# Moving roundings of x, of hidden and of the output between VectorE, ScalarE and GpSimd in a one-core block kernel

## The chip, the core and the metric

The kernel runs on one core of one Trainium2 chip, as one launch. The metric is the device time in microseconds. In the profile, PE is TensorE, DVE is VectorE, ACT is ScalarE, POOL is GpSimd and SP is SyncE; L510 is line 510 of the kernel.

## The reference

A transformer block: 49 image patches and 77 text tokens per sequence, 16 sequences, 192 channels (126 x 16 = 2016 rows). After the embedding and a neighborhood attention (not touched by the change) comes a feed-forward layer whose operands are rounded to 8 bits, cut here to what matters:

```python
cs = 2.0 ** round_ln(global_max_x ** 0.5 / max_weight ** 0.5)
xq = fq_act_asym(x / cs)                       # 0..255, one scale and zero point for the whole tensor
h  = gelu(xq @ fq_weight(w1 * cs).T + b1)      # 768 hidden channels
hq = fq_act_sym(h)                             # -128..127, one scale for the whole tensor
out = fq_act_asym(hq @ fq_weight(w2).T + b2)   # scale and zero point need the extremes of the whole result

def fq_act_asym(x):
    scale = max((max(x.max(), 0) - min(x.min(), 0)) / 255, 1e-8)
    zp = round(-min(x.min(), 0) / scale)
    return (clip(round(x / scale) + zp, 0, 255) - zp) * scale
result = h1 + out                              # h1: what went into the layer norm ahead of this layer
```

Each of the three scales needs an extreme of a whole tensor, so the stages can't overlap across them: x is rounded when its extremes are known, hidden when all gelus are done, the output when all pairs are out of the second product.

## The kernel before

Every engine has its own instruction stream, written out by hand, with semaphores between them; an engine works through its stream strictly in order. The part that the change touches is the feed-forward layer.

**First product.** x stands transposed in `xt`, 96 partitions (half the channels), c = 0 and 1 for the halves, 2016 columns in four pieces of 512, 512, 512 and 480. Rounding one half of one piece is one instruction that writes fp16 (`xq`), `xt * xsc`, then the minimum with a cap: the scale holds a factor of 2^-24, so that fp16 rounds to whole steps by itself. GpSimd does seven of the eight (L510), VectorE the second half of piece 0 (L1207). VectorE then rounds the weights `w1qt` in three parts, `round_w1(0)` to `round_w1(2)` (L1215), two instructions each. TensorE works through fifteen `UNITS` of (chunk k of 128 hidden channels, columns): m = 0 to 3 are chunks 0 and 1 on pieces 0 and 1, m = 4 to 7 are chunks 2 to 5 on both of these pieces, m = 8 to 14 are all chunks on pieces 2 and 3 (L787). m = 0, 1 and 4 wait for parts of the weights; the units of chunk 0 wait for the pieces. Four pairs of banks hold results, and ScalarE takes each unit out with one gelu (L931) into `hidden`. VectorE follows with nine maxima over hidden (L1224): over m = 0 and 1, 2 and 3, and so on up to 10 and 11, then 12, 13 and 14 alone.

**Second product.** Once the scale of hidden is found (L1236 to L1240), hidden is rounded to fp16 (`hq`) in five column cuts of 256, 256, 512, 512 and 480. For each cut, `ROUND_H` tells how many of the six chunks GpSimd (L523), VectorE (L1244) and ScalarE (L937) take. GpSimd first rounds the bias into three bf16 parts (`b2_split`, L514, L516, L518), with two steps of VectorE between (L1247, L1251); its chunks of hidden stand behind that in its stream. TensorE makes eight pairs of tiles, each 12 matmuls (L817) and a bias matmul (L802). VectorE takes each pair out of PSUM, scales it and keeps its maximum (`take_y`, L1255), and makes minima over several pairs (`minimum`, L1260).

**Output.** From the extremes VectorE works out the scale, its inverse, the zero point and `yback`, minus zero point times scale (L1284 to L1290). The 16 tiles of the output go in six groups of 2, 3, 3, 3, 3 and 2 tiles (`STORES`). A group is rounded to uint8 with its zero point (`round_y`: groups 0 to 3 by VectorE, L1294; groups 4 and 5 by ScalarE, L945). ScalarE adds `yback` to h1 of all six groups (L943), in the order of `SCALAR_OUTPUT`, and VectorE computes the result, rounded times scale plus shifted h1 (L1303). SyncE stores each group when its result is done (L552, L554).

Of the kernel before, what the change touches and what calls it, by code (L numbers as in the profile page):

```python
# [74 lines left out]

STORES = [(0, 2), (2, 5), (5, 8), (8, 11), (11, 14), (14, 16)]
# [83 lines left out]
def build(nc, patches, patch_last, wp, rowvecs, txt, ids, hid, rpb, w1, w1t, w2, out):  # L160
    with ExitStack() as ctx:
        def sb(name, shape, dt=F32):
            return ctx.enter_context(nc.sbuf_tensor(name, shape, dt))

        def sem(name):
            return ctx.enter_context(nc.semaphore(name))
# [14 lines left out]
        def view(arena, start, shape, rows=128):  # L181
# [113 lines left out]
        ymaxs = sb("ymaxs", [128, NPAIR + 1])  # L295
        ymins = sb("ymins", [128, NPIECE + 2])
        yext = sb("yext", [128, 2])
        ysc = sb("ysc", [128, 8])
        yu = arena_e[:, 0:QTILES * EMB // 4].bitcast(U8).rearrange("p (b c) -> p b c", b=QTILES)
        res = view(arena_c, 0, [QTILES, EMB])  # L300
# [23 lines left out]
            sem(n) for n in ("hmax_done", "hscale_step", "hq_by_vector", "hq_by_scalar", "hq_by_pool"))  # L324
        y_taken, yext_done, yscale_step, yu_by_vector, res_done = (
            sem(n) for n in ("y_taken", "yext_done", "yscale_step", "yu_by_vector", "res_done"))
# [4 lines left out]
        xln_by_scalar, h1_by_scalar, xt_saved, cs_sqrt, x_scaled, gscale_done, gelu_done, yu_by_scalar, h1_shifted = (  # L331
            sem(n) for n in ("xln_by_scalar", "h1_by_scalar", "xt_saved", "cs_sqrt", "x_scaled", "gscale_done", "gelu_done", "yu_by_scalar", "h1_shifted"))

# [66 lines left out]
        def piece(n):  # L400
            return slice(PIECE * n, min(PIECE * (n + 1), TOKENS))
# [9 lines left out]
        def _(pool):  # L411
# [114 lines left out]
        def _(sp):  # L526
# [19 lines left out]
            sp.dma_start(w1_sb[:, :], w1).then_inc(ld_w1, 16)  # L546
            for g, (first, last) in enumerate(STORES):
# [7 lines left out]
            sp.wait_ge(stored, 16 * (len(STORES) + 1))  # L555

        @block.tensor
        def _(pe):
# [216 lines left out]
            for m, (k, first, last) in enumerate(UNITS):  # L775
                if m in (0, 1, 4):
                    pe.wait_ge(w1q_done, 2 * (min(k, 2) + 1))
                bank = 2 * (m % 4)
                if m >= 4:
                    pe.wait_ge(gelu_done, m - 3)  # L780
                for at in range(first, last, PIECE):
                    if k == 0:
                        pe.wait_ge(x_by_vector, 1)
                        pe.wait_ge(x_by_pool, 2 * (at // PIECE) + 1)
                    end = min(at + PIECE, last)
                    for c in range(2):
                        mm = pe.matmul(PS[:, bank + (at - first) // PIECE, 0:end - at], w1qt[:, c, 128 * k:128 * (k + 1)], xq[:, c, at:end], start=(c == 0), stop=(c == 1))  # L787
                mm.then_inc(hid_ready, 1)
# [16 lines left out]
            for j in range(NPAIR):  # L805
# [19 lines left out]
        def _(act):  # L825
# [114 lines left out]
            for kind, g in SCALAR_OUTPUT:  # L940
                tiles = slice(*STORES[g])
                if kind == "shift":
                    act.activation(h1[:, tiles, :], h1[:, tiles, :], ACT.Identity, bias=ysc[:, 4:5]).then_inc(h1_shifted, 1)  # L943
                else:
                    act.activation(yu[:, tiles, :], y[:, tiles, :], ACT.Identity, scale=ysc[:, 1:2], bias=ysc[:, 3:4]).then_inc(yu_by_scalar, 1)  # L945

        @block.vector
        def _(dve):
# [267 lines left out]

            for part in range(3):
                round_w1(part)

# [41 lines left out]

            for n in range(1, NPIECE):
                take_y(2 * (n - 1))
                take_y(2 * (n - 1) + 1)
                minimum(n - 1, 2 * n - 2, 2 * n)
            take_y(NPAIR - 2)
            minimum(NPIECE - 1, NPAIR - 2, NPAIR - 1)
            take_y(NPAIR - 1)
            minimum(NPIECE, NPAIR - 1, NPAIR)

# [20 lines left out]

            def round_y(g):
                tiles = slice(*STORES[g])
                dve.tensor_scalar(yu[:, tiles, :], y[:, tiles, :], yinv, yzero, ALU.mult, ALU.add).then_inc(yu_by_vector, 1)  # L1294

            def result(g):
                tiles = slice(*STORES[g])
                if g in ROUNDED_BY_SCALAR:
                    dve.wait_ge(yu_by_scalar, ROUNDED_BY_SCALAR.index(g) + 1)
                else:  # L1300
                    dve.wait_ge(yu_by_vector, g + 1)
                dve.wait_ge(h1_shifted, g + 1)
                dve.scalar_tensor_tensor(out=res[:, tiles, :].rearrange("p b c -> p (b c)"), in0=yu[:, tiles, :].rearrange("p b c -> p (b c)"), scalar=yscale,  # L1303
                                         in1=h1[:, tiles, :].rearrange("p b c -> p (b c)"), op0=ALU.mult, op1=ALU.add).then_inc(res_done, 1)
# [101 lines left out]
```

## Time and profile before

| | us |
|---|---|
| median of 3 runs | 152.15 |
| their range | 152.06 to 153.72 |
| the profiled execution | 152.15 |
| its span, first to last instruction | 150.4 |

The span's busy shares are PE 81%, DVE 78%, ACT 58% and POOL 45%. The stages that the change touches lie in the last third: the rounding of x and the first product from about 100 to 124 us, the second product to about 139, the output to the end. Shares over the whole span say little here, as each stage has another engine that ends last; the views by time are read instead. An idle time in a row is that of the engine just before the instruction, with what ended it.

### The profile page before, as it was taken

Reading aid. Unit: us, or ns where it says so; the run is one execution under the profiler, and the core shown is the slowest. Engines: PE = TensorE matmul, PEld = TensorE weight load, DVE = VectorE, ACT = ScalarE, POOL = GpSimd, SP = SyncE. Lnnn points to the kernel's source line nnn. Section 1 sums busy time; section 2 is a strip of 40 time slices with the busy share of each in tenths; the row PEclk is TensorE's granted clock in tenths of the full one; section 3 lists DMA queues with packets and bytes.
Section 4 is the critical chain, followed back from the end, with each engine's and each line's share of the span. In section 5 each row is a group of like instructions: output and inputs, shape, how many; then the busy total and the mean of one; then the engine's idle time right before and its main releaser. Section 6 shows DMA issues by size and latency. Waiting matters only on the chain.

```text
span 150.4 us, 3502 instructions
## 1 busy us (share of the span) xinstructions
PE 121.7 (81%) x1203; PEld 89.9 (60%) x1203; DVE 117.1 (78%) x448; ACT 86.8 (58%) x246; POOL 66.9 (45%) x99
## 2 busy tenths in 40 slices
PE   7979997799999799979999779876696989695100
PEld 7868984344967566647776558764232478694100
DVE  3029989986587998998888689887458797899793
ACT  3001411594447999978999657423477945910390
POOL 5003482300000557999999984039994003920000
PEclk9999999999999999999999999999969999999955
DMA  4799993000000000000000000000000000000047
GB/s 155 255 354 395 247 272 130 0 0 0 4 0 0 2 4 2 4 0 7 0 9 0 4 0 0 7 0 0 0 0 0 0 0 4 0 0 0 0 145 267
DMA packets 4468, 8.52 MB, mean 57 GB/s; under 512 B 507, under 2 KB 2651, under 8 KB 4452
## 3 DMA queue, kind: packets, MB, share of 16 engines
q1 hardware_dynamic: 4308, 7.73, 16.2%
q10 hardware_dynamic: 144, 0.59, 1.0%
q8 instruction: 9, 0.15, 0.4%
q14 instruction: 7, 0.06, 0.1%
HBM read 6.77 MB, written 1.55 MB: 55 GB/s over the span
## 4 chain that ended last, share of the span: by engine, by line
POOL 30%; PE 27%; DVE 23%; ACT 6%; DMA 5%; issue 5%; DVEq 1%; SPq 1%; ACTq 0%; POOLq 0%
POOL arena_h L510 10%; POOL arena_b L466 8%; POOL xln L471 7%; PE PS L577 5%; DMA arena_a<-in_patches 5%; DVE hmaxs L1224 4%; PE PS L817 3%; PE PS L669 3%; PE PS L662 3%; POOL rstd L479 3%; PE PS L657 2%; ACT arena_f L943 2%; PE PS L699 2%; PE PS L726 2%; ACT arena_a L931 2%
## 5 line engine op out<-in xcount | busy, mean ns | idle before, releaser
L466 POOL TENSOR_TENSOR arena_b<-arena_b,rden 128x512 f32<-128x512 f32 x16 | 16.7, 1042 | 23.3 <-DVE rden L1082 23.3
L876 ACT ACTIVATE arena_b<-arena_a,negmax 128x128 f32<-128x128 f32 x64 | 25.0, 395 | 1.2 <-DVE negmax L1070 1.2
L563 PE MATMUL PS<-ones 128*128 128x128 f32 x142 | 20.5, 298 | 1.5 <-POOL spread L424 1.1
L563 PEld LDWEIGHTS PS<-ones 128*128 128x128 f32 x142 | 18.7, 209 | 2.6 <-POOL spread L424 1.1
L1224 DVE TENSOR_REDUCE hmaxs<-arena_a 128x1 f32<-128x1024 f32 (+5 forms) x9 | 13.6, 1550 | 6.0 <-ACT arena_a L931 6.0
L931 ACT ACTIVATE arena_a<-PS,w_sb,gscale 128x512 f32<-128x512 f32 (+3 forms) x15 | 14.3, 1025 | 6.2 <-PE PS L787 6.2
L510 POOL TENSOR_SCALAR arena_h<-arena_c,xsc,xs 96x512 f16<-96x512 f32 (+1 forms) x7 | 14.4, 2059 | 6.8 <-DVE xs L1198 6.8
L1070 DVE CUSTOM_DVE_ANT_0 arena_a<-PS,arena_g 128x128 f32<-128x128 f32 x64 | 14.9, 286 | 2.9 <-PE PS L699 2.0
L577 PE MATMUL PS<-wp_sb,arena_a 128*128 128x192 f32 (+1 forms) x84 | 15.3, 332 | 1.3 <-DMA arena_a<-in_patches 1.1
L787 PE MATMUL PS<-arena_h,w1qt 96*128 96x512 f16 (+1 forms) x48 | 12.4, 418 | 3.9 <-POOL arena_h L510 3.9
L577 PEld LDWEIGHTS PS<-wp_sb,arena_a 128*128 128x128 f32 (+1 forms) x84 | 12.8, 179 | 2.8 <-DMA arena_a<-in_patches 1.4
L840 ACT ACTIVATE std<-mv,eps_ln 128x1 f32<-128x1 f32 (+2 forms) x8 | 2.4, 296 | 20.6 <-DVE mv L954 20.6
L876 ACT ACTIVATION_READ_ACCUMULATOR arena_b<-arena_a,negmax 128x1 f32 x64 | 12.5, 195 | 0.0
L454 POOL TENSOR_TENSOR arena_d<-htok,arena_e 128x192 f32<-128x192 f32 (+1 forms) x7 | 5.3, 761 | 15.4 <-DVE arena_e L960 15.4
L726 PE MATMUL PS<-ident,arena_b 128*128 128x128 f32 x64 | 10.1, 280 | 2.1 <-POOL arena_b L466 2.1
L787 PEld LDWEIGHTS PS<-arena_h,w1qt 96*128 96x128 f16 x48 | 5.0, 106 | 10.9 <-issue 7.0
L883 ACT ACTIVATE arena_e<-PS 128x512 f32<-128x512 f32 x16 | 9.4, 586 | 3.4 <-PE PS L726 3.4
L471 POOL TENSOR_SCALAR xln<-arena_f,mv,rstd 128x192 f32<-128x192 f32 x10 | 10.6, 1062 | 0.5
L699 PE MATMUL PS<-arena_a 24*64 24x128 f32 x256 | 10.4, 279 | 0.0
L943 ACT ACTIVATE arena_f<-arena_f,ysc 128x576 f32<-128x576 f32 (+1 forms) x6 | 4.0, 709 | 9.6 <-DVE ysc L1290 9.6
L817 PE MATMUL PS<-w2qt,arena_b 128*128 128x192 f16 x96 | 9.2, 246 | 0.0
L731 PE MATMUL PS<-wout,ot 128*128 128x192 f32 x32 | 9.2, 369 | 0.0
(205 smaller groups left out, 268.1 us busy)
## 6 DMA issues: line engine op xcount, KB each, us to landing
arena_a<-in_patches SPq DMA_DIRECT2D x6, 384.0 KB, 8.2
out<-arena_c SPq DMA_DIRECT2D x4, 288.0 KB, 2.2
w_sb<-in_w SPq DMA_DIRECT2D x1, 579.0 KB, 16.9
wp_sb<-in_wp ACTq DMA_DIRECT2D x1, 576.0 KB, 4.8
arena_f<-in_w SPq DMA_DIRECT2D x1, 576.0 KB, 12.7
arena_g<-in_w1t SPq DMA_DIRECT2D x1, 576.0 KB, 14.6
hid_sb<-in_hid SPq DMA_DIRECT2D x1, 545.5 KB, 9.4
arena_b<-in_ids SPq DMA_DIRECT2D x1, 385.0 KB, 11.1
```

The lines of the kernel that those rows point to most:

```text
L466: pool.tensor_tensor(prob[:, i % 3, :, :], prob[:, i % 3, :, :], rden[:, i % 2, :].rearrange("p (n a) -> p n a", a=1).to_broadcast([128, 4 ...
L471: pool.tensor_scalar(xln[:, n % 4, :], h1[:, n, :], mv2[:, n, 0:1], rstd2[:, n:n + 1], ALU.subtract, ALU.mult).then_inc(xln_ready, 1)
L510: pool.tensor_scalar(xq[:, c, piece(n)], xt[:, c, piece(n)], xsc[:, c:c + 1], xs[0:HALF, 3:4], ALU.mult, ALU.min).then_inc(x_by_pool, 1)
L563: pe.matmul(PS[:, bank, 0:128], ones[:, :], ones[:, :], start=True, stop=True)
L577: mm = pe.matmul(PS[0:r, bank, 0:EMB], patch_sb[:, at + r * k:at + r * (k + 1)], wp_sb[:, k, :], start=(k == 0), stop=(k == PK - 1))
L699: mm = pe.matmul(scores_of(i, 2 * (h // 2) + s)[64 * (h % 2):64 * (h % 2 + 1)], qt[rows, t0:t0 + SUB_W, :].rearrange("p t b -> p (t b)"), ...
L787: mm = pe.matmul(PS[:, bank + (at - first) // PIECE, 0:end - at], w1qt[:, c, 128 * k:128 * (k + 1)], xq[:, c, at:end], start=(c == 0), sto ...
L817: pe.matmul(PS[:, 2 + j % 6, EMB * n:EMB * (n + 1)], hq[:, k, at:at + TILE], w2qt[:, k, :], start=(n == 0 and k == 0), stop=False, skip_gr ...
L876: act.activation(prob[:, i % 3, n, :], biased[:, i % 2, n, :], ACT.Exp, bias=negmax[:, i % 2, n:n + 1], scale=-1.0, accum_out=sums[:, i % ...
L931: act.activation(hidden[:, k, first:last], PS[:, 2 * (m % 4):2 * (m % 4) + 2, :].rearrange("p n t -> p (n t)")[:, 0:last - first], ACT.Gel ...
L1070: dve.tensor_tensor_reduce(biased[:, i % 2, n, :], scores_of(i, n), rpb_sb[:, pattern(2 * i + n % 2), n // 2, :], -1.0, 3.0e38, ALU.add, A ...
L1224: dve.tensor_reduce(hmaxs[:, n:n + 1], hidden[:, k:k + last - first, at:end], AX.XY, ALU.max, apply_absolute_value=True).then_inc(hmax_don ...
```

## The change

The rounding of x: the two halves of piece 1 go from GpSimd to VectorE, which does them between `round_w1(1)` and `round_w1(2)`. The rounding of hidden: GpSimd takes one chunk of cut 2 from VectorE, three instead of two of cut 3, two instead of three of cut 4, and ScalarE's shares follow. The bias of the first pair is added after the matmuls of the second pair. The minima are over pairs 0 to 2, 3 to 5, 6 and 7 in place of 0 and 1, 2 and 3, 4 and 5, 6, 7. The output: groups 0 to 2 are rounded by VectorE to fp16, with the 2^-24 in the scale and a cap, without a zero point, and added to h1 as it is; groups 3 to 5 are rounded by ScalarE to uint8, with two constants (scale and zero point) that ScalarE computes itself, and only their h1 is shifted. The step that made the zero point on VectorE is gone from the chain of scales; `yback` is computed behind VectorE's third rounding, with a small step for the other scale. The rounded groups stand in other arenas.

```diff
-ROUNDED_BY_SCALAR = [4, 5]
-SCALAR_OUTPUT = [("shift", 0), ("shift", 1), ("shift", 2), ("round", 4), ("shift", 3), ("round", 5), ("shift", 4), ("shift", 5)]
+GROUPS = [(0, 2), (2, 5), (5, 8), (8, 11), (11, 14), (14, 16)]
+ROUNDED_BY_VECTOR, ROUNDED_BY_SCALAR = (0, 1, 2), (3, 4, 5)
...
+MINIMA = [(0, 3), (3, 6), (6, 7), (7, 8)]
-ROUND_H = [(0, 3, 3), (0, 3, 3), (0, 3, 3), (2, 0, 4), (3, 0, 3)]
+ROUND_H = [(0, 3, 3), (0, 3, 3), (1, 2, 3), (3, 0, 3), (2, 0, 4)]
...
             pool.wait_ge(scale_step, 10)
-            for n in range(NPIECE):
+            for n in (0, 2, 3):
                 for c in range(2 if n else 1):
...
                     if k == 0:
-                        pe.wait_ge(x_by_vector, 1)
-                        pe.wait_ge(x_by_pool, 2 * (at // PIECE) + 1)
+                        pe.wait_ge(x_by_vector, 1 if at == 0 else 3)
+                        pe.wait_ge(x_by_pool, max(2 * (at // PIECE) - 1, 1))
...
-                if m >= 3:
+                if m >= 2:
                     pe.wait_ge(hq_by_pool, sum(part[0] for part in ROUND_H[0:m + 1]))
...
-                add_bias(j)
+                if j == 1:
+                    add_bias(0)
+                if j:
+                    add_bias(j)
...
+            act.wait_ge(yscale_step, 6)
+            act.activation(ysc[:, 8:9], ysc[:, 1:2], ACT.Copy, scale=UNIT).then_inc(yconst_done, 1)
+            act.wait_ge(yscale_step, 7)
+            act.activation(ysc[:, 9:10], ysc[:, 2:3], ACT.Copy, scale=UNIT, bias=-MAGIC).then_inc(yconst_done, 1)
+            act.wait_ge(yconst_done, 2)
+            def round_y(g):
+                act.activation(yu[:, tiles, :], y[:, tiles, :], ACT.Identity, scale=ysc[:, 8:9], bias=ysc[:, 9:10]).then_inc(yu_by_scalar, 1)
+            def shift_h1(g):
+                act.activation(h1[:, tiles, :], h1[:, tiles, :], ACT.Identity, bias=ysc[:, 10:11]).then_inc(h1_shifted, 1)
+            round_y(ROUNDED_BY_SCALAR[0])
             act.wait_ge(yscale_step, 9)
+            shift_h1(ROUNDED_BY_SCALAR[0])
+            for g in ROUNDED_BY_SCALAR[1:]:
+                round_y(g)
+                shift_h1(g)
...
-            for part in range(3):
-                round_w1(part)
+            round_w1(0)
+            round_w1(1)
+            for c in range(2):
+                dve.tensor_scalar(xq[:, c, piece(1)], xt[:, c, piece(1)], xsc[:, c:c + 1], xcap[0:HALF, :], ALU.mult, ALU.min).then_inc(x_by_vector, 1)
+            round_w1(2)
...
-            dve.wait_ge(yscale_step, y_step(dve.tensor_scalar(yzp, ylow, yinv, MAGIC, ALU.mult, ALU.add)))
-            dve.wait_ge(yscale_step, y_step(dve.tensor_scalar(yzero, yzp, MAGIC, None, ALU.subtract)))
-            y_step(dve.scalar_tensor_tensor(out=yback, in0=yzero, scalar=-1.0, in1=yscale, op0=ALU.mult, op1=ALU.mult))
+            dve.wait_ge(yscale_step, y_step(dve.tensor_scalar(yzp, ylow, yinv, MAGIC / UNIT, ALU.mult, ALU.add)))
+            dve.wait_ge(yscale_step, y_step(dve.tensor_scalar(ycap, yzp, -1.0, (MAGIC + 255.0) / UNIT, ALU.mult, ALU.add)))
...
-                dve.tensor_scalar(yu[:, tiles, :], y[:, tiles, :], yinv, yzero, ALU.mult, ALU.add).then_inc(yu_by_vector, 1)
+                dve.tensor_scalar(yr[:, tiles, :], y[:, tiles, :], yinv, ycap, ALU.mult, ALU.min).then_inc(y_rounded, 1)
...
             round_y(0)
             round_y(1)
             result(0)
             round_y(2)
+            dve.wait_ge(yconst_done, 2)
+            y_step(dve.scalar_tensor_tensor(out=yback, in0=ysc[:, 9:10], scalar=-1.0 / UNIT, in1=yscale, op0=ALU.mult, op1=ALU.mult))
+            y_step(dve.tensor_scalar(yunit, yscale, 1.0 / UNIT, None, ALU.mult))
             result(1)
-            round_y(3)
-            for g in range(2, len(STORES)):
+            result(2)
+            dve.wait_ge(yscale_step, 10)
+            for g in ROUNDED_BY_SCALAR:
                 result(g)
```

## Rows read from the trace of the kernel before

**Rows 1.** The chain that ended last, by time: start us, us, what

```profile
100.02 14.36 POOL arena_h L510 x7
...
117.40 6.61 DVE hmaxs L1224 x5
```

**Rows 2.** Timeline, GpSimd in the first product: start us, us, engine line, shapes, idle before

```profile
100.02 2.23 POOL L510 TENSOR_SCALAR arena_h<-arena_c,xsc,xs 96x512 f16<-96x512 f32 x1 [6.76 <-DVE xs L1198]
102.25 2.06 POOL L510 TENSOR_SCALAR arena_h<-arena_c,xsc,xs 96x512 f16<-96x512 f32 x1
...
112.41 1.96 POOL L510 TENSOR_SCALAR arena_h<-arena_c,xsc,xs 96x480 f16<-96x480 f32 x1
```

**Rows 3.** Timeline, VectorE's rounding of x and round_w1(2)

```profile
101.27 0.52 DVE L1207 TENSOR_SCALAR arena_h<-arena_c,xsc,xs 96x512 f16<-96x512 f32 x1
...
103.00 1.40 DVE L1215 SCALAR_TENSOR_TENSOR w1qt<-arena_g,small,PS 96x512 f16<-96x512 f32 x2
```

**Rows 4.** Timeline, ScalarE's gelus in the first product

```profile
103.72 0.78 ACT L931 ACTIVATE arena_a<-PS,w_sb,gscale 128x512 f32<-128x512 f32 x1 [2.25 <-PE PS L787]
104.39 0.77 ACT L931 ACTIVATE arena_a<-PS,w_sb,gscale 128x512 f32<-128x512 f32 x1
...
111.85 1.20 ACT L931 ACTIVATE arena_a<-PS,w_sb,gscale 128x1024 f32<-128x1024 f32 x1 [0.50 <-PE PS L787]
112.96 1.20 ACT L931 ACTIVATE arena_a<-PS,w_sb,gscale 128x1024 f32<-128x1024 f32 x1
115.12 1.18 ACT L931 ACTIVATE arena_a<-PS,w_sb,gscale 128x992 f32<-128x992 f32 x1 [0.97 <-PE PS L787]
```

**Rows 5.** Busy time by stretch: us, length, busy by engine, granted clock, DMA

```profile
104.05:106.50 2.45, 0.00 (x0) 0.02 (x1) 1.57 (x2) 1.11 (x2) 2.45 (x3) 1.00 0.00 0
108.70:111.40 2.70, 2.70 (x8) 0.98 (x7) 1.16 (x2) 2.19 (x2) 2.70 (x2) 0.50 0.00 0
112.95:114.50 1.55, 0.16 (x1) 0.01 (x1) 1.03 (x2) 1.20 (x2) 1.42 (x1) 1.00 0.00 0
114.50:119.50 5.00, 4.75 (x22) 2.07 (x22) 4.07 (x2) 4.38 (x5) 0.00 (x0) 1.00 0.00 0
```

**Rows 6.** Timeline, second product: bias, pairs, GpSimd's first chunk, take_y and minima

```profile
126.82 0.75 DVE L1244 TENSOR_SCALAR arena_b<-arena_a,hs 128x768 f16<-128x768 f32 x1
...
129.02 0.34 PE L802 MATMUL PS<-b_split,part_sel 128*128 128x384 bf16 x1 [1.21 <-POOL b_split L518]
...
129.06 0.69 POOL L523 TENSOR_SCALAR arena_b<-arena_a,hs 128x512 f16<-128x512 f32 x1
...
130.34 1.15 PE L817 MATMUL PS<-w2qt,arena_b 128*128 128x192 f16 x12
...
135.16 0.62 DVE L1255 CUSTOM_DVE_ANT_0 arena_d<-PS,w2row,hs 128x384 f32<-128x384 f32 x1 [0.16 <-PE PS L802]
...
135.81 0.95 DVE L1260 TENSOR_REDUCE ymins<-arena_d 128x1 f32<-128x768 f32 x1
...
138.46 0.55 DVE L1260 TENSOR_REDUCE ymins<-arena_d 128x1 f32<-128x384 f32 x1
```

**Rows 7.** The chain that ended last, in the output

```profile
141.48 0.17 DVE ysc L1290
...
143.62 0.76 ACT arena_e L945
144.38 0.67 ACT arena_f L943
145.05 0.60 ACT arena_e L945
```

**Rows 8.** Timeline, VectorE in the output

```profile
142.97 0.58 DVE L1294 TENSOR_SCALAR arena_e<-arena_d,ysc 128x576 uint8<-128x576 f32 x1
...
143.46 0.81 DVE L1303 SCALAR_TENSOR_TENSOR arena_c<-arena_e,ysc,arena_f 128x576 f32<-128x576 uint8 x1
...
147.15 0.61 DVE L1303 SCALAR_TENSOR_TENSOR arena_c<-arena_e,ysc,arena_f 128x384 f32<-128x384 uint8 x1
```

More of the change, by code:

```diff
@@ L295, in build @@
         ymaxs = sb("ymaxs", [128, NPAIR + 1])
-        ymins = sb("ymins", [128, NPIECE + 2])
+        ymins = sb("ymins", [128, len(MINIMA) + 1])
         yext = sb("yext", [128, 2])
-        ysc = sb("ysc", [128, 8])
-        yu = arena_e[:, 0:QTILES * EMB // 4].bitcast(U8).rearrange("p (b c) -> p b c", b=QTILES)
+        ysc = sb("ysc", [128, 12])
+        yu = arena_b[:, 0:QTILES * EMB // 4].bitcast(U8).rearrange("p (b c) -> p b c", b=QTILES)
+        yr = arena_e[:, 0:QTILES * EMB // 2].bitcast(FP16).rearrange("p (b c) -> p b c", b=QTILES)
         res = view(arena_c, 0, [QTILES, EMB])
@@ L324, in build @@
             sem(n) for n in ("hmax_done", "hscale_step", "hq_by_vector", "hq_by_scalar", "hq_by_pool"))
-        y_taken, yext_done, yscale_step, yu_by_vector, res_done = (
-            sem(n) for n in ("y_taken", "yext_done", "yscale_step", "yu_by_vector", "res_done"))
+        y_taken, yext_done, yscale_step, y_rounded, res_done = (
+            sem(n) for n in ("y_taken", "yext_done", "yscale_step", "y_rounded", "res_done"))
         wout_done, std_ready, lnt_taken, g_done, spread_by_scalar = (
@@ L330, in build @@
         p_ready, pt_taken, ot_saved = (sem(n) for n in ("p_ready", "pt_taken", "ot_saved"))
-        xln_by_scalar, h1_by_scalar, xt_saved, cs_sqrt, x_scaled, gscale_done, gelu_done, yu_by_scalar, h1_shifted = (
-            sem(n) for n in ("xln_by_scalar", "h1_by_scalar", "xt_saved", "cs_sqrt", "x_scaled", "gscale_done", "gelu_done", "yu_by_scalar", "h1_shifted"))
+        xln_by_scalar, h1_by_scalar, xt_saved, cs_sqrt, x_scaled, gscale_done, gelu_done, yu_by_scalar, yconst_done, h1_shifted = (
+            sem(n) for n in ("xln_by_scalar", "h1_by_scalar", "xt_saved", "cs_sqrt", "x_scaled", "gscale_done", "gelu_done", "yu_by_scalar", "yconst_done", "h1_shifted"))
         block = ctx.enter_context(nc.Block())
@@ L546, in _ @@
             sp.dma_start(w1_sb[:, :], w1).then_inc(ld_w1, 16)
-            for g, (first, last) in enumerate(STORES):
+            for g, (first, last) in enumerate(GROUPS):
                 sp.wait_ge(res_done, g + 1)
@@ L937, in _ @@
                 act.activation(hq[:, chunks, slice(*CUTS[m])], hidden[:, chunks, slice(*CUTS[m])], ACT.Copy, scale=hs[:, 4:5]).then_inc(hq_by_scalar, 1)
-            act.wait_ge(yscale_step, 9)
[L940 to L945, printed above, removed]
+            act.wait_ge(yscale_step, 6)
[4 more added lines that the diff above has]
+            def round_y(g):
+                tiles = slice(*GROUPS[g])
+                act.activation(yu[:, tiles, :], y[:, tiles, :], ACT.Identity, scale=ysc[:, 8:9], bias=ysc[:, 9:10]).then_inc(yu_by_scalar, 1)
+            def shift_h1(g):
+                tiles = slice(*GROUPS[g])
+                act.activation(h1[:, tiles, :], h1[:, tiles, :], ACT.Identity, bias=ysc[:, 10:11]).then_inc(h1_shifted, 1)
+            round_y(ROUNDED_BY_SCALAR[0])
+            act.wait_ge(yscale_step, 9)
+            shift_h1(ROUNDED_BY_SCALAR[0])
+            for g in ROUNDED_BY_SCALAR[1:]:
+                round_y(g)
+                shift_h1(g)
         @block.vector
@@ L1260, in minimum @@
                 dve.tensor_reduce(ymins[:, n:n + 1], y[:, 2 * first:2 * last, :], AX.XY, ALU.min).then_inc(yext_done, 1)
[L1262 to L1269, printed above, removed]
+            for n, (first, last) in enumerate(MINIMA):
+                for j in range(first, last):
+                    take_y(j)
+                minimum(n, first, last)
             ystep = [0]
@@ L1279, in _ @@
             y_step(dve.tensor_reduce(yext[:, 0:1], ymaxs[:, :], AX.X, ALU.max))
-            dve.wait_ge(yext_done, NPIECE + 1)
+            dve.wait_ge(yext_done, len(MINIMA))
             y_step(dve.tensor_reduce(yext[:, 1:2], ymins[:, :], AX.X, ALU.min, negate=True))
             dve.wait_ge(ext_ready, 2)
-            yscale, yinv, yzp, yzero, yback, ymax, ylow, yspan = (ysc[:, k:k + 1] for k in range(8))
+            yscale, yinv, yzp, ycap, ymax, ylow, yspan, yback, yunit = (ysc[:, k:k + 1] for k in (0, 1, 2, 3, 5, 6, 7, 10, 11))
@@ L1296, in result @@
             def result(g):
-                tiles = slice(*STORES[g])
+                tiles = slice(*GROUPS[g])
                 if g in ROUNDED_BY_SCALAR:
                     dve.wait_ge(yu_by_scalar, ROUNDED_BY_SCALAR.index(g) + 1)
-                else:
-                    dve.wait_ge(yu_by_vector, g + 1)
-                dve.wait_ge(h1_shifted, g + 1)
-                dve.scalar_tensor_tensor(out=res[:, tiles, :].rearrange("p b c -> p (b c)"), in0=yu[:, tiles, :].rearrange("p b c -> p (b c)"), scalar=yscale,
+                    dve.wait_ge(h1_shifted, ROUNDED_BY_SCALAR.index(g) + 1)
+                    rounded, scale = yu, yunit
+                else:
+                    dve.wait_ge(y_rounded, g + 1)
+                    rounded, scale = yr, yscale
@@ L1304, in result @@
+                dve.scalar_tensor_tensor(out=res[:, tiles, :].rearrange("p b c -> p (b c)"), in0=rounded[:, tiles, :].rearrange("p b c -> p (b c)"), scalar=scale,
                                          in1=h1[:, tiles, :].rearrange("p b c -> p (b c)"), op0=ALU.mult, op1=ALU.add).then_inc(res_done, 1)
```

9 lines of the change are left out of this document (4 added, 5 removed).

## Prediction

> **What bounds the kernel now.** I read the page first, for the chain that ended last: it names GpSimd's line 510, the rounding of x, ahead of every other line. Then I read that chain in order of time. From 100.02 to 114.38 us it is nothing but seven of these roundings, 14.36 us; from 117.40 VectorE's maxima run 6.61 us without a gap [rows 1]; between them stands a gelu that starts at 115.12 [rows 4]. So the stage between 100 and 124 us hangs on GpSimd. ScalarE's gelus have gaps in this stage that matmuls end ([rows 4]: 0.50 and 0.97 us), and the matmuls wait for GpSimd. From 124 us the scale of hidden is found, and the second product follows. From there the views that matter are the timeline around the late bias [rows 6] and, for the output, the chain and the timeline of its last 9 us [rows 7, 8]. In the output the chain runs on ScalarE: shift, round, shift, round, shift [rows 7].
>
> The sum is made against the profiled execution: 152.15 us, which is also the median of the three runs; its span is 150.4 us, and 1.75 us lie around it.
>
> **Part one, the second piece of x.** GpSimd keeps five of its seven operations, VectorE takes two. On GpSimd an operation of 96x512 takes 2.06 us (the first, 2.23) and one of 96x480 1.96 [rows 2]. Five of them from 100.02: 2.23 + 2 x 2.06 + 2 x 1.96 = 10.27, so they end at 110.3 instead of 114.38. On VectorE the same operation, same shape, took 0.52 us [rows 3], and it ran from 101.27 to 101.79, wholly inside GpSimd's first operation.
>
> What do the two operations push back? On VectorE, behind them, round_w1(2), which before ran from 103.00 to 104.40 [rows 3]. It moves by at most 2 x 0.52 = 1.04, to 105.4. Waiting for it is the fifth unit of the first product (chunk 2, m = 4); waiting for the piece itself is the third unit (m = 2), which gets it at 104.05 instead of 106.4, right behind the second unit. ScalarE starts at 103.72 as before and needs 104.39 - 103.72 = 0.67 us from one short gelu to the next [rows 4], so four short ones end their turn at 106.4. The fifth unit's matmuls start at 105.5 and need 4 x 0.216 = 0.86 us (22 in 4.75 us at full clock [rows 5]), so its gelu starts at about 106.5. Long gelus follow each other in 112.96 - 111.85 = 1.11 us [rows 4]; four of them: the ninth unit (m = 8) could start its gelu at 110.9.
>
> The ninth unit also needs GpSimd's last piece. Before, its gelu came 115.12 - 114.38 = 0.74 us after GpSimd's end; now that gives 111.0. So the two conditions are within 0.1 us of each other; the bound passes from GpSimd to ScalarE almost exactly. One thing is unknown: GpSimd's first operation was 0.17 us longer than the others, and it is the one that overlapped VectorE's operation. If the overlap is the reason, two more overlaps cost 0.34. Bounds for the ninth gelu: 111.0 and 111.4; nothing sets them apart, so I take the middle, 111.2. Before it was 115.12: 3.9 us gained (3.7 to 4.1). VectorE has to keep up: the last five maxima take 6.61 us for 5952 columns [rows 1], so maxima 0 to 3, 6144 columns, take 6.8 us. From 105.4, and with what they wait for ScalarE, VectorE is free by about 113.2, when the tenth gelu ends (111.2 + 2 x 1.1 = 113.4). From there the 6.61 us follow as before and shift whole.
>
> On contention the Trainium skill speaks against this step: SBUF — State Buffer, section "Who interferes with whom", states that VectorE in a two-port mode and GpSimd lock a shared pair of ports for a whole instruction, and that the one that issues second fully blocks. The trace disagrees for VectorE's operation of 0.52 us, which started and ended inside GpSimd's 2.23 us. What the rule would do here is the second rival below.
>
> **Part two, the first pair's bias and the roundings of hidden.** Before, the first pair's matmuls are done before the bias row exists, and TensorE idles 1.21 us until 129.02, when GpSimd's third split is there [rows 6]. Now pair 1 runs in that gap (one pair is 1.15 us, and VectorE's rounding for it ended at 126.82 + 0.75 = 127.57 [rows 6]). Two biases follow at 129.02, and pair 2 could start at about 129.36 instead of 130.34. But ROUND_H now gives GpSimd one chunk of cut 2, which pairs 2 and 3 need; GpSimd takes chunks only behind the split, and its first chunk ran from 129.06 to 129.75 [rows 6]. With 0.1 for the hand-over pair 2 starts at 129.85: 0.49 gained, not 0.98. Later chunks do not bind: GpSimd needs six by 0.67 each, the fourth at 131.8 for pair 4 (132.2), the sixth at 133.1 for pair 6 (134.5). VectorE has one chunk less in cut 2, ScalarE ends as before (32 columns fewer).
>
> From there VectorE decides. Before, take_y(5) started at 135.16, released by TensorE, and the last minimum ended at 139.01: 3.85 us [rows 6]. Now take_y(5) starts 0.49 earlier, but behind it stands a minimum over three pairs. For two pairs it took 0.95 and for one 0.55 [rows 6], so for three about 1.35: 0.40 longer. Net gain 0.49 - 0.40 = 0.1. The regrouping saves one minimum in all, but puts the heavy one where VectorE is already the bound. Bounds: if GpSimd's chunk were free, 0.98 - 0.40 = 0.5 gained; if the chunk or the minimum come out 0.2 to 0.3 longer, 0.2 lost.
>
> **Part three, the output.** The scale chain loses one step of VectorE ahead of the first rounding (two are removed, one is added); the removed last one took 0.17 [rows 7], and nothing of the first rounding waited for it, so I count half. Gain 0.08. The roundings write fp16 in place of uint8; the fp16 operation of 512 elements took 0.52 [rows 3], which fits 0.58 for 576 of uint8 [rows 8], so I cost the type at nothing. VectorE then does three roundings and two small steps (0.17 each, [rows 7]) instead of four roundings. Half the shifts of h1 go.
>
> ScalarE computes two constants of one column as soon as yinv and yzp are there, just ahead of 141.48, and rounds group 3, 0.76 [rows 7]: done by 142.8, even if the constants take 0.3 each. Its shift of group 3 waits for yback, which VectorE issues behind its third rounding: that ended at 142.97 + 0.58 = 143.55 [rows 8], now 143.47, so yback is there at about 143.6. That wait hides the constants. What waits behind it on ScalarE is the whole rest: 0.67 + 0.76 + 0.67 + 0.60 [rows 7] and a shift of the last, smaller group at some 0.6 = 3.3 us, end 146.9. VectorE's results 1 to 4 (four of at most 0.81 [rows 8] from 143.65) end at 146.9 too. The last result takes 0.61 and ends at 147.5; before it ended at 147.15 + 0.61 = 147.76. Gain 0.2, with 0.45 and a loss of 0.2 as bounds (yback earlier by a step, or results and small steps without overlap). The stores behind it are as before.
>
> **Sum.** 3.9 + 0.1 + 0.2 = 4.2: 152.15 - 4.2 = 147.95, say 147.9 us (span 146.2). Own range: 152.15 - (4.1 + 0.5 + 0.45) = 147.1 to 152.15 - (3.7 - 0.2 - 0.2) = 148.85.
>
> **Rivals.** First, the clock. Before, TensorE stood still from 104.05 to 106.50, and from 108.70 to 111.40 the granted clock was 0.50, the lower level of 1.2 GHz [rows 5]. At half the clock a unit takes 2 x 0.86 = 1.73 us, 0.62 more than ScalarE. GpSimd hid that. If it comes again at the fifth to eighth unit, 2.7 us hold about two units: 1.2 us lost, 149.1. Against it: TensorE's gap before the fifth unit now is 0.6 us, and a later gap (0.16 us of work in the 1.55 from 112.95) left the clock at 1.00 [rows 5]. 8%.
>
> Second, the ports. If VectorE's two operations each wait until GpSimd is between two operations, the first runs at 104.3 and the second, behind GpSimd's next, at 106.9 to 107.4; round_w1(2) ends at 108.8, the fifth gelu starts at 109.8, the ninth at 114.2: 0.9 gained there, 150.95, within 1%. 6%. And if GpSimd takes its five operations without letting VectorE in, VectorE's two run from 110.3 to 111.35, round_w1(2) ends at 112.75, the fifth gelu starts at 113.75, the ninth at 118.2, 3.1 later than before: 154.95, slower. It decides where the two together wait over 4.2 us, some two of GpSimd's operations. Against both stands the 0.52 us inside the 2.23. 3%.
>
> Third, the late stages lose: the wait for GpSimd's chunk, the minimum over three pairs or ScalarE's wait for yback come out dearer, by 0.7 in all: 148.6. 5%.
>
> **Chances.** The forecast has 78%. A measurement of this kernel tells about 1% from no change. Faster by over 1% are the forecast, the clock and the late stages: 0.91; within 1% 0.06; slower 0.03. The range 147.1 to 149.2 takes in the clock.
>
> **What would show it.** Line 510 with five operations ending at 110.3 to 110.6; VectorE's two at 103 to 104, 0.52 each; gelus in one row from 103.7, with under 0.5 us of gaps, ending near 118; a granted clock of 1.00 there; an idle of 0.5 us on TensorE ahead of pair 2, released by GpSimd; an idle of about 1.1 us on ScalarE ahead of the first shift. Operations of 0.52 that start only at GpSimd's ends, or a gelu gap of over 1 us, would make the prediction wrong.

## The result and the profile after

The changed kernel takes 147.86 us (median of five, 147.84 to 148.87) against 152.18: a ratio of 0.971 (95% interval 0.967 to 0.975). Forecast were 147.9 us and a range of 147.1 to 149.2. The profiled execution is the longest of the five, 148.87 us with a span of 147.1; the other four have spans of 146.1. Its extra 1.0 us lies outside what the change does: GpSimd's first rounding of x starts at 100.66 instead of 100.02, late from the first loads on, and the spread of the output's extremes took 1.1 instead of 0.75 us (below).

The chain that ended last, changed kernel, in order of time (start us, us, what):

```profile
100.66 10.34 POOL arena_h L510 x5
...
111.73 2.26 ACT arena_a L934 x2
...
114.01 6.62 DVE hmaxs L1243 x5
...
131.97 1.35 DVE ymins L1279
...
135.81 1.08 PE PS L824 x4
...
140.48 0.77 ACT arena_f L954
```

The seven roundings of [rows 1] are five, 10.34 us for 14.36, and the 6.6 us of maxima stand behind them as before. The timeline of the first product shows GpSimd, VectorE's two roundings (L1236), the matmuls of the fifth and the ninth unit and the ninth gelu; it answers to [rows 2 to 4]:

```profile
100.66 2.23 POOL L510 TENSOR_SCALAR arena_h<-arena_c,xsc,xs 96x512 f16<-96x512 f32 x1 [6.76 <-DVE xs L1214]
102.89 2.15 POOL L510 TENSOR_SCALAR arena_h<-arena_c,xsc,xs 96x512 f16<-96x512 f32 x1
105.03 2.06 POOL L510 TENSOR_SCALAR arena_h<-arena_c,xsc,xs 96x512 f16<-96x512 f32 x1
...
103.58 0.53 DVE L1236 TENSOR_SCALAR arena_h<-arena_c,xsc,xs 96x512 f16<-96x512 f32 x1
104.04 0.53 DVE L1236 TENSOR_SCALAR arena_h<-arena_c,xsc,xs 96x512 f16<-96x512 f32 x1
...
105.95 0.82 PE L787 MATMUL PS<-arena_h,w1qt 96*128 96x512 f16 x3 [0.28 <-DVE w1qt L1231]
111.13 0.56 PE L787 MATMUL PS<-arena_h,w1qt 96*128 96x480 f16 x2 [1.12 <-POOL arena_h L510]
111.73 1.18 ACT L934 ACTIVATE arena_a<-PS,w_sb,gscale 128x992 f32<-128x992 f32 x1 [0.21 <-PE PS L787]
```

VectorE's two ran inside GpSimd's second operation, 0.53 us each. ScalarE waits 0.21 us ahead of the ninth gelu, where it waited 0.97: GpSimd is still the bound, by 0.2 us only. The busy time by stretch says what the clock did in this stage (us, length, busy PE, PEld, DVE, ACT, POOL, granted clock, DMA, GB/s), and answers to [rows 5]:

```profile
103.60:106.00 2.40, 2.12 (x11) 0.71 (x11) 2.40 (x6) 1.65 (x3) 2.40 (x2) 1.00 0.00 0
106.00:109.00 3.00, 3.00 (x15) 1.35 (x16) 2.27 (x2) 3.00 (x4) 3.00 (x2) 1.00 0.00 0
109.00:111.00 2.00, 1.01 (x5) 0.28 (x3) 1.64 (x1) 2.00 (x3) 1.98 (x2) 1.00 0.00 0
```

It stays at the upper level. In the second product (timeline, as [rows 6]) the two biases come together, TensorE then waits 0.38 us for GpSimd's first chunk, and VectorE's minimum over three pairs takes 1.35 us:

```profile
125.62 0.50 PE L802 MATMUL PS<-b_split,part_sel 128*128 128x384 bf16 x2 [0.21 <-POOL b_split L518]
126.50 1.15 PE L817 MATMUL PS<-w2qt,arena_b 128*128 128x192 f16 x12 [0.38 <-POOL arena_b L523]
...
131.31 0.62 DVE L1274 CUSTOM_DVE_ANT_0 arena_d<-PS,w2row,hs 128x384 f32<-128x384 f32 x1 [0.37 <-PE PS L802]
131.97 1.35 DVE L1279 TENSOR_REDUCE ymins<-arena_d 128x1 f32<-128x1152 f32 x1
```

In the output (timeline, as [rows 7, 8]) ScalarE waits 1.18 us for yback ahead of its first shift, and the last result waits 0.29 us for the last shift:

```profile
138.44 0.87 ACT L950 ACTIVATE arena_b<-arena_d,ysc 128x576 uint8<-128x576 f32 x1
140.48 0.77 ACT L954 ACTIVATE arena_f<-arena_f,ysc 128x576 f32<-128x576 f32 x1 [1.18 <-DVE ysc L1327]
...
143.88 0.62 DVE L1319 SCALAR_TENSOR_TENSOR arena_c<-arena_b,ysc,arena_f 128x384 f32<-128x384 uint8 x1 [0.29 <-ACT arena_f L954]
```

### The profile page after: what moved, and what is told of

Same layout as the page of the kernel before. It is cut to its first block, busy times and chain, and to the rows that moved or that the text cites. A ratio compares the mean times of both kernels' runs of the same rounds, so it can differ in the third digit from the quotient of the medians.

```text
span 147.1 us, 3499 instructions
## 1 busy us (share of the span) xinstructions
PE 122.1 (83%) x1203; PEld 91.2 (62%) x1203; DVE 116.6 (79%) x449; ACT 85.8 (58%) x246; POOL 63.5 (43%) x98
## 4 chain that ended last, share of the span: by engine, by line
PE 29%; POOL 28%; DVE 26%; ACT 6%; issue 5%; DMA 3%; POOLq 1%; ACTq 1%; DVEq 0%
POOL arena_b L466 8%; PE PS L577 8%; POOL xln L471 7%; POOL arena_h L510 7%; DVE hmaxs L1243 4%; DMA wp_sb<-in_wp 3%; PE PS L669 3%; PE PS L662 3%; PE PS L817 3%; POOL rstd L479 3%; PE PS L657 2%; PE PS L699 2%; DVE ymins L1279 2%; PE PS L726 2%; ACT arena_a L934 2%
## 5 line engine op out<-in xcount | busy, mean ns | idle before, releaser
L577 PE MATMUL PS<-wp_sb,arena_a 128*128 128x192 f32 (+1 forms) x84 | 16.8, 357 | 0.5 <-DMA wp_sb<-in_wp 0.5
L577 PEld LDWEIGHTS PS<-wp_sb,arena_a 128*128 128x128 f32 (+1 forms) x84 | 14.6, 198 | 1.8 <-DMA wp_sb<-in_wp 0.8
L510 POOL TENSOR_SCALAR arena_h<-arena_c,xsc,xs 96x512 f16<-96x512 f32 (+1 forms) x5 | 10.3, 2073 | 6.8 <-DVE xs L1214 6.8
L787 PE MATMUL PS<-arena_h,w1qt 96*128 96x512 f16 (+1 forms) x48 | 10.8, 376 | 1.4 <-POOL arena_h L510 1.1
L1018 DVE TENSOR_TENSOR htok<-PS,vec_sb 128x192 f32<-128x192 f32 (+1 forms) x7 | 2.4, 347 | 8.6 <-PE PS L577 8.6
L726 PEld LDWEIGHTS PS<-ident,arena_b 128*128 128x128 f32 x64 | 7.0, 140 | 3.5 <-POOL arena_b L466 3.1
```

The source lines that it names most:

```text
L577: mm = pe.matmul(PS[0:r, bank, 0:EMB], patch_sb[:, at + r * k:at + r * (k + 1)], wp_sb[:, k, :], start=(k == 0), stop=(k == PK - 1))
L726: mm = pe.transpose(PS[:, 4, 128 * n:128 * (n + 1)], prob[:, i % 3, n, :], ident[:, :])
```

## The experiments

Whole times scatter here by up to one per cent from comparison to comparison (the kernel before had medians of 152.2 to 153.9), so the small edits are read from the stages of the profiled executions. The stages are cut where one event starts all that follows: the first rounding of x; the start of the reduction over the nine maxima of hidden; the first matmul that spreads the output's extremes (before L821, after L824); the reduction of what it spread (before L1284, after L1299); the end of the last result; the end of the span. Each number is a difference of two starts or ends in one timeline, in us (the end of the span, and with it the stores, to 0.1):

| kernel | x to maxima | second product | spread | output | stores | span |
|---|---|---|---|---|---|---|
| before | 24.02 | 15.22 | 0.75 | 7.75 | 2.6 | 150.4 |
| changed | 19.99 | 15.16 | 1.10 | 7.59 | 2.6 | 147.1 |
| again | 20.01 | 15.17 | 0.75 | 7.59 | 2.6 | 147.5 |
| x_alone | 20.00 | 15.22 | 0.75 | 7.75 | 2.6 | 146.4 |
| second_alone | 25.01 | 15.16 | 0.75 | 7.76 | 2.6 | 151.3 |
| output_alone | 24.75 | 15.22 | 0.75 | 7.59 | 2.6 | 151.8 |
| chunk_back | 20.00 | 14.62 | 0.75 | 7.60 | 2.6 | 146.5 |
| minima_pairs | 20.00 | 14.82 | 1.06 | 7.59 | 2.6 | 146.1 |
| yback_early | 20.00 | 15.17 | 1.02 | 7.05 | 2.8 | 147.1 |
| x_four_more | 23.88 | 15.17 | 1.05 | 7.59 | 2.6 | 150.3 |
| before_kept | 25.01 | 15.21 | 0.75 | 7.76 | 2.6 | 151.4 |
| two_edits | 19.99 | 14.83 | 0.75 | 7.03 | 2.8 | 145.4 |
| all_three | 20.00 | 14.29 | 0.75 | 7.04 | 2.8 | 144.9 |
| all_three_again | 19.99 | 14.28 | 0.75 | 7.04 | 2.8 | 144.7 |

What lies ahead of the first rounding of x (99.9 to 101.4 us) is the same program in all of them.

**The changed kernel once more.** No edit.

> The changed kernel as it is, profiled once more. In its first profiled execution TensorE's matmuls that spread the extremes of the output (line 824) took 1.08 us at a granted clock of 0.60 to 0.50 (before: 0.72 us, at 1.00), and GpSimd's first rounding of x began at 100.66 instead of 100.02. Theory A, both belong to that one execution: here line 824 takes 0.72, line 510 begins near 100.0, and the span is near 146.1. Theory B, the change itself pushes TensorE's clock down at the end of the second product: 1.08 us again.

148.24 us, a ratio of 0.969 (0.964 to 0.973). The spread took 0.75 us, so theory A holds for it; but the same matmuls took 1.02 to 1.06 in three other kernels. In the changed kernel's first profile the granted clock was 0.60 over the spread and 0.50 behind it, after 2.23 us in which TensorE had nothing to do. The kernel before waits there too (1.84 us), and the second profile waited 2.24 us without a fall: whether the clock falls ahead of these matmuls differs from profile to profile. The four long spreads are among the nine profiles of kernels that have the whole change, with or without a further edit, and none is among the five others. So theory B isn't ruled out for a part of the executions, where it would cost the change some 0.3 us. Theory A's other half missed: the first rounding was late here too, at 101.37.

**Part one alone.**

```diff
-            for n in range(NPIECE):
+            for n in (0, 2, 3):
...
+            for c in range(2):
+                dve.tensor_scalar(xq[:, c, piece(1)], ...).then_inc(x_by_vector, 1)
             round_w1(2)
```

> The kernel before with the first part alone: piece 1 of x rounded by VectorE between round_w1(1) and round_w1(2). My theory: GpSimd was the bound up to the ninth unit, so this part carries nearly all of the gain: 4.0 us less, 148.15, a ratio of 0.974. Rival: part of the gain is only there together with the later parts; then it stays above 149.

149.12 us, 0.972 (0.968 to 0.976); the stage of x takes 20.00 us, to 0.01 what it takes in the whole change, and every other stage is as before. This part is 4.0 of the change's gain; its span, 146.4, is 4.0 under the 150.4 of the kernel before. The whole time alone would not decide, as it lies just above the rival's 149: four of the six executions have 2.1 to 2.2 us outside the span, where the changed kernel has 1.8.

**Part two alone.** ROUND_H, MINIMA and the late bias as in the change.

> The kernel before with the second part alone: late bias of pair 0, GpSimd's chunk of cut 2, minima over three pairs. My theory: TensorE's pairs 2 to 7 come 0.45 us earlier, and the minimum over pairs 3 to 5 (1.35 in place of 0.95 us) takes 0.40 of it back: 152.1, a change of 0.0 to 0.1. Rival: TensorE's 0.45 us reach the end, 151.7.

152.19 us, 0.996 (0.991 to 1.000). The second product takes 15.16 for 15.22: 0.06. My theory, not the rival. The stage of x, which this kernel has as before, took 25.01 us here instead of 24.02. That is the clock (busy time by stretch, columns as above):

```profile
112.00:114.00 2.00, 0.00 (x0) 0.00 (x0) 2.00 (x2) 0.96 (x1) 2.00 (x2) 1.00 0.00 0
114.00:116.00 2.00, 1.50 (x6) 0.71 (x7) 1.28 (x1) 0.90 (x1) 0.35 (x1) 0.83 0.00 0
116.00:118.00 2.00, 2.00 (x6) 0.76 (x5) 0.42 (x1) 1.46 (x2) 0.00 (x0) 0.50 0.00 0
```

TensorE's first wait for GpSimd, 2.47 us ahead of the third unit, was followed by no fall here. So the units behind it ran at the upper level, the wait for GpSimd's last piece grew to 3.10 us (1.41 in the kernel before), and the fall came behind that one, where the ninth unit and the next ones had to pass at 0.50.

**Part three alone.** The output as in the change.

> The kernel before with the third part alone: three groups rounded to fp16 without a zero point, three by ScalarE, yback behind the third rounding. My theory: ScalarE waits 1.2 us for yback and then works to the end without a gap: 0.2 us less, 151.95. Rival: the output is bound by VectorE's own work, and its shorter list gives 0.5 us or more, 151.6.

152.93 us, 0.996 (0.991 to 1.001). The output takes 7.59 for 7.75: 0.16, near the 0.2 of the theory. The stage of x took 24.75, with the fall behind the second wait as in second_alone.

**GpSimd's chunk of cut 2 given back.**

```diff
-ROUND_H = [(0, 3, 3), (0, 3, 3), (1, 2, 3), (3, 0, 3), (2, 0, 4)]
+ROUND_H = [(0, 3, 3), (0, 3, 3), (0, 3, 3), (3, 0, 3), (2, 0, 4)]
...
-                if m >= 2:
+                if m >= 3:
```

> The changed kernel, but GpSimd takes no chunk of cut 2 (VectorE keeps three, as before the change). My theory: pair 2 no longer waits for GpSimd's first chunk (an idle of 0.7 us on TensorE goes) and all later pairs come 0.5 us earlier; VectorE behind take_y(5) works without a gap, and it had 0.37 us of waiting ahead of take_y(5), so 0.35 to 0.5 us reach the end: 147.45. Rival: VectorE, which gets 512 columns more to round, is late for take_y and nothing is gained, 147.85.

148.43 us, 0.972 (0.967 to 0.976). Pair 2 follows the two biases at once, and the second product takes 14.62, 0.55 less, a little over the 0.35 to 0.5 expected. The mechanism is as expected, and the shortest span, 145.6, is 0.5 under the changed kernel's 146.1; the whole time doesn't show it, since in four of its six executions 2.4 to 2.9 us lie outside the span, where the changed kernel has 1.8.

**Minima over two pairs each.**

```diff
-MINIMA = [(0, 3), (3, 6), (6, 7), (7, 8)]
+MINIMA = [(0, 2), (2, 4), (4, 6), (6, 8)]
```

> The changed kernel with minima over pairs 0-1, 2-3, 4-5 and 6-7. My theory: behind take_y(5) VectorE is the bound; its tail changes from 1.35 + 0.55 + 0.55 us of minima to 0.95 + 0.95, 0.5 us less, and the minima over the early pairs fall into waits for TensorE: 147.35. Rival: the pairs, not VectorE, end the stage; then the larger minimum over the last two pairs (0.95 in place of 0.55) makes it 0.3 us slower, 148.15.

148.49 us, 0.971 (0.966 to 0.975); the second product takes 14.82, 0.35 less, not the 0.5 expected. The whole time shows no gain; the shortest span, 145.8, is 0.3 under the changed kernel's. VectorE's timeline in this kernel:

```profile
131.35 0.95 DVE L1279 TENSOR_REDUCE ymins<-arena_d 128x1 f32<-128x768 f32 x1
132.22 0.61 DVE L1274 CUSTOM_DVE_ANT_0 arena_d<-PS,w2row,hs 128x384 f32<-128x384 f32 x1
...
132.99 0.62 DVE L1274 CUSTOM_DVE_ANT_0 arena_d<-PS,w2row,hs 128x384 f32<-128x384 f32 x1 [0.16 <-PE PS L802]
133.65 0.95 DVE L1279 TENSOR_REDUCE ymins<-arena_d 128x1 f32<-128x768 f32 x1
```

With the lighter minimum VectorE waits for the last pair (0.16 us): TensorE has become the bound again, which takes the missing 0.15.

**yback earlier.**

```diff
             round_y(0)
+            dve.wait_ge(yconst_done, 2)
+            y_step(... yback ...)
+            y_step(... yunit ...)
             round_y(1)
             result(0)
             round_y(2)
-            (the same three lines)
```

> The changed kernel with yback and yunit computed behind VectorE's first rounding instead of its third. My theory: ScalarE's 1.18 us of waiting ahead of the first shift of h1 goes, ScalarE ends over 1 us earlier, and VectorE's own list becomes the bound of the output: 0.5 us less, 147.35. Rival: the stores or VectorE end the output already, and the two small steps only move 0.15 us: 147.85 to 148.0.

147.97 us, 0.968 (0.963 to 0.972). The output takes 7.05 for 7.59, and 0.2 comes back in the stores. The whole time lies in the rival's range; the two shortest executions, 147.58 and 147.66, are 0.2 to 0.3 under the changed kernel's shortest, 147.84. ScalarE's shift follows its first rounding without a wait and the chain behind it runs on VectorE:

```profile
139.60 0.76 ACT L954 ACTIVATE arena_f<-arena_f,ysc 128x576 f32<-128x576 f32 x1
...
142.29 0.60 ACT L954 ACTIVATE arena_f<-arena_f,ysc 128x384 f32<-128x384 f32 x1
```

ScalarE ends at 142.89, and the last result starts at 143.74, when VectorE is free. So the wait of 1.18 us did set the end of the output, and the stores, as the rival had it, hold back a part of what its removal gives.

**Four more roundings on VectorE.**

```diff
+            for n in range(4):
+                dve.tensor_scalar(spare[:, n, :], xt[:, n % 2, piece(1)], ...)
             round_w1(2)
```

> The changed kernel, and VectorE makes four more roundings of piece 1 into a spare buffer that nothing reads, ahead of round_w1(2), while GpSimd rounds x. It measures the overlap. Theory 1, an overlap lengthens GpSimd's operation (0.17 us each, as its first operation suggested): line 510 takes 10.3 + 0.7 us in all. Theory 2, the first operation is long for another reason and an overlap costs under 0.05 each: line 510 stays at 10.3 to 10.5. Theory 3, the shared ports block the second comer: VectorE's operations start at the ends of GpSimd's, with 1 us or more between them. By theories 1 and 2 VectorE's operations follow each other every 0.46 us, round_w1(2) comes 1.85 us later, the fifth gelu with it, and the time is 149.4 (of 1.85 us, 0.4 go into slack).

152.88 us, 0.998 (0.993 to 1.002): all of the gain gone, not the third of it that was expected. Its timeline, five of VectorE's six operations and GpSimd's second to fourth:

```profile
102.99 0.54 DVE L1237 TENSOR_SCALAR arena_h<-arena_c,xsc,xs 96x512 f16<-96x512 f32 x1
103.44 0.54 DVE L1237 TENSOR_SCALAR arena_h<-arena_c,xsc,xs 96x512 f16<-96x512 f32 x1
103.90 0.82 DVE L1239 TENSOR_SCALAR spare<-arena_c,xsc,xs 96x512 f16<-96x512 f32 x1
104.65 0.98 DVE L1239 TENSOR_SCALAR spare<-arena_c,xsc,xs 96x512 f16<-96x512 f32 x1
...
106.01 0.93 DVE L1239 TENSOR_SCALAR spare<-arena_c,xsc,xs 96x512 f16<-96x512 f32 x1
...
102.30 2.15 POOL L511 TENSOR_SCALAR arena_h<-arena_c,xsc,xs 96x512 f16<-96x512 f32 x1
104.44 2.23 POOL L511 TENSOR_SCALAR arena_h<-arena_c,xsc,xs 96x512 f16<-96x512 f32 x1
106.65 2.12 POOL L511 TENSOR_SCALAR arena_h<-arena_c,xsc,xs 96x480 f16<-96x480 f32 x1
```

Its busy time by stretch, columns as above:

```profile
106.00:108.00 2.00, 0.00 (x0) 0.00 (x0) 2.00 (x4) 0.55 (x1) 2.00 (x2) 1.00 0.00 0
108.00:110.00 2.00, 1.69 (x5) 0.67 (x6) 2.00 (x3) 0.06 (x1) 2.00 (x2) 0.66 0.00 0
110.00:112.00 2.00, 2.00 (x6) 0.76 (x5) 0.50 (x1) 1.50 (x2) 0.72 (x1) 0.50 0.00 0
```

GpSimd's five took 10.66 us instead of 10.34: 0.08 for each further overlap, between theories 1 and 2. Three of VectorE's operations took 0.82 to 0.98 us instead of 0.53; these three ran across the start of one of GpSimd's operations or just behind it, and those in the middle of one (the fifth took 0.53) didn't suffer. Why is not settled: the slow three also write another buffer than the first two, though the fifth does as well. Theory 3 falls: none waited for the end of a GpSimd operation of 2.1 us. So round_w1(2) came 3.0 us later (6.80 for 3.84 us behind GpSimd's first start), not 1.85. TensorE waited 3.23 us for it, and then the clock fell to 0.50: the first rival of the prediction, brought about. Together they make the stage 3.9 us longer.

**The waits of the kernel before, filled.** The kernel before, with

```diff
+                if m == 2:
+                    keep_clock(7, 11)
...
+                    if m == 8 and at == 3 * PIECE:
+                        keep_clock(1, 6)
```

> The kernel before, with 11 and 6 idle-time matmuls of ones on TensorE in its two waits for GpSimd's pieces (ahead of the third unit and in the ninth). In all three profiles of kernels in which GpSimd rounds piece 1, the granted clock fell to 0.50 for some 3 us after one of these waits: after the first in the kernel before (24.0 us from the first rounding of x to the end of the maxima), after the second in two others (24.8 and 25.0). Theory A, the waits cause it, and where it falls decides up to 1 us: here no stretch of this stage is below 1.00, the stage takes 24.0, and the remaining 4.0 us to the changed kernel are GpSimd's time alone. Theory B, part of the change's gain is the clock even where it seemed hidden: the stage takes 23.5 or less. Theory C, TensorE's idle time is not the cause: the clock falls again.

153.03 us, 1.002 (0.998 to 1.006): no gain, and neither A nor C as written. Three stretches of this kernel:

```profile
104.00:106.00 2.00, 2.00 (x20) 2.00 (x19) 1.20 (x2) 1.21 (x2) 2.00 (x2) 1.00 0.00 0
...
112.00:114.00 2.00, 0.81 (x8) 0.62 (x6) 2.00 (x2) 1.03 (x1) 2.00 (x2) 1.00 0.00 0
...
116.00:118.00 2.00, 2.00 (x6) 0.73 (x5) 0.46 (x1) 1.52 (x3) 0.00 (x0) 0.50 0.04 8
```

The first wait is full of work, and no fall follows it. The second filling ends at 112.81, a wait of 1.75 us for GpSimd's last piece is left, and the fall comes behind that one; the stage takes 25.01. But second_alone, without any filling, has the same course and the same 25.01, and output_alone has the fall behind its second wait too: that the filling of the first wait moved the fall isn't shown.

The executions that were not profiled say more. In seven of the twelve the mean granted clock over the span is 0.971 to 0.974, where none of the 68 executions of the kernel before in these comparisons is above 0.963; the profiled one has 0.960. Five of the seven have spans of 150.3 to 150.5 us, which is the span of the kernel before. That fits a stage without a fall that still takes 24.0 us, as theory A has it, but no profile of such an execution was kept. The rows agree: the ninth gelu starts 15.11 us behind the first rounding of x in second_alone, where no fall lies ahead of it, and 15.10 in the kernel before, where one does. GpSimd sets it in both.

**Two edits, and all three.** minima_pairs and yback_early together; then chunk_back with both.

> The changed kernel with minima over pairs 0-1, 2-3, 4-5, 6-7 and yback behind the first rounding, but with GpSimd's chunk of cut 2 as in the change. By stages: second product 14.8, output 7.05, 0.15 more for the stores: a span of 145.4. With all three edits the span fell to 144.9, but 2.7 us instead of 1.8 lay outside the span, and the time was 147.78, as of the changed kernel. Theory A, that extra comes with the chunk given back to VectorE (there it was 2.4): here 1.8 lie outside and the time is 147.2. Theory B, it comes with an earlier end of any kind, or with that chip: 147.7 to 147.9.

> The changed kernel with the three edits together: GpSimd takes no chunk of cut 2, minima over pairs 0-1, 2-3, 4-5, 6-7, yback behind the first rounding. By stages of the single runs: rounding of x to the last maximum of hidden 20.0 us as in the changed kernel, second product 15.17 - 0.55 - 0.35 = 14.3, output 7.05, and 0.15 more for the stores, which lie closer together: 1.3 us less than the changed kernel, 146.5. Rival: the edits share one bound (VectorE's tail behind take_y(5)), and the second product stays at 14.6 to 14.8: 146.9.

> All three edits once more, on the chip of the run above: by theory A a span near 145.0 and a time near 147.7, 2.7 outside; by theory B, if that chip was the cause, 146.8 with 1.8 outside.

Two edits: 147.14 us (147.12 to 147.17), 0.962 (0.957 to 0.967); the stages add up as forecast, and the span of 145.3 to 145.4 is 0.7 under the changed kernel's 146.1. All three: 147.78 us, 0.971 (0.968 to 0.974), and on the chip of the two edits 147.46 (146.62 to 148.21), 0.963 (0.958 to 0.969). The span is 144.7 to 145.1 in nine of their twelve executions, some 0.5 less than with two edits, but in ten of the twelve 2.2 to 3.0 us lie outside it. In the two with 1.8 the time is 146.62 and 146.71. On the same chip all six executions of the two edits have 1.8. That fits theory A, that the chunk given back brings it, but only in part: of all kernels in which GpSimd has this chunk, 2 of 51 executions have 2.2 us or more outside; of the kernel before, in which it hasn't, 21 of 68; and of before_kept, in which it hasn't either, none of 12. What the extra time is, the profile doesn't show, since it lies outside the span, and the cause stays open.

## Why the prediction was right, and where not

**The bound.** Right: the stage of x went from 24.02 to 20.0, 4.0 us of the 4.3 gained, and part one alone gives it. The forecast of 3.9 was 0.1 short for one term, the overlap, which I put at half of 0.34. The two overlaps cost 0.09 together (2.15 for 2.06); GpSimd's first operation takes 2.23 to 2.24 in all fourteen profiles, and its 0.17 are not the price of VectorE's two; whether they are that of the one rounding that VectorE makes inside it in every kernel, no run tested. Some price there is: 0.08 for each further overlap in x_four_more.

**The passing of the bound.** Right in size. Counted from the first rounding of x as in the kernel before, ScalarE was free for the ninth gelu at 110.9, as forecast, and GpSimd's last piece let it start at 111.1, between the 111.0 and 111.4 of the forecast: the wait is 0.21 us. VectorE was free in time; it waited 0.17 for the tenth gelu.

**The second product.** Right in mechanism and size: 0.06 for the 0.1 forecast. The wait ahead of pair 2 was 0.38 us, put at 0.5, and the minimum over three pairs took the 1.35 predicted. chunk_back and minima_pairs show both halves: one holds back 0.55 us and the other 0.35, and the change keeps neither gain; all_three has both (14.29).

**The output.** Right: 0.16 for 0.2, with the stores as before. The wait for yback was 1.18, predicted 1.1, and yback_early shows that it sets the end.

**The first rival, the clock.** Here a step missed. I took the fall in the kernel before as hidden behind GpSimd. It was in the profile shown; in second_alone, output_alone and before_kept, whose stage of x is that of the kernel before, filled or not, it came behind the second wait, and the stage took 24.75 to 25.01 us. So what I called a risk of the changed kernel was also a cost of the kernel before, up to 1.0 us in those profiles. That it is what makes the executions of the kernel before with spans of 151.2 to 151.5 longer than those of 150.4 is likely, but none of them was profiled. All nine profiles with 20.0 us kept 1.00 in that stage; TensorE's waits are 0.28 and 1.12 us there in the first of them. The 4.0 us gained in this stage are against an execution with the fall hidden, and owe nothing to the clock.

**The second rival, the ports.** It did not come in either form: VectorE's roundings of 0.53 us ran inside GpSimd's 2.15, and the worst of x_four_more took 0.98. The rule of the Trainium skill (SBUF — State Buffer, "Who interferes with whom"), that of VectorE in a two-port mode and GpSimd the one that issues second fully blocks, doesn't agree with these traces if the roundings ran in such a mode, which no view shows. But the direction, that the two slow each other, is there, and it costs VectorE 0.3 to 0.45 us an operation in three of the six of x_four_more.

## What to carry to other kernels

An operation that costs four times as much on one engine (2.06 against 0.53 us) is moved with most profit up to the point where the next bound stands, here ScalarE's own row of gelus 0.2 us away; work out that point first, from the durations of the row behind. Where a stage ends on a serial tail, look at which item of the tail comes last: a minimum over three pairs in place of two gave back what the earlier pairs had won, and a small step that stands three instructions too late held back another 0.35 us. And judge edits of 0.3% by stages between fixed events, not by whole times.

## What the runs showed of the hardware

- TensorE's granted clock fell to 0.50, the level of 1.2 GHz, in the stage of x in all five profiles of kernels that let TensorE wait long for its pieces or weights there (1.75 to 3.23 us ahead of the fall), and in none of the nine others (1.13 us at most). A long wait was not always followed by a fall: 2.47 us was in the kernel before, and wasn't in second_alone and output_alone. The low stretch lay behind the wait, when work was already running again: in the kernel before, the wait ended at 106.5 and 0.50 was read from 108.7 on. Whether a later wait for another engine hides that stretch is worth up to 1.0 us (24.02 against 25.01).
- With both waits filled in part by idle-time matmuls, the profiled execution still fell behind the 1.75 us that were left; seven of its twelve executions had a mean clock about 0.01 above the highest of the kernel before (0.971 to 0.974 against 0.963).
- A rounding of VectorE that runs across the start of one of GpSimd's, or begins 0.21 us behind it, took 0.82 to 0.98 us, in the middle of one 0.53; GpSimd's operation grew by 0.09 to 0.17.
- Executions with the same span within 0.2 us (144.7 and 144.9) had 3.0 and 1.8 us outside the span, so a shorter span isn't always a shorter time.
